# Attention's turns in another order: the copied logits, the position sums, the statistics and a quarter of a product

## What was changed

In VectorE's list the logits and positions (`read_routed`) are copied out between the two row maxima of turn 0, where they stood behind both; the position sums move from turn 0 to the end of the turn 3 before it (SLOT 36 becomes 35), with two waits of GpSimd renumbered to match; the `bn_stats` of turn 1 moves into turn 2, behind the subtraction of the low half; and the small steps of turn 3 are put in another order. In ScalarE's list the exponential of the logits moves from between the two exponentials of turn 1 to the end of turn 0. In TensorE's list the first of the four quarters of the output product moves in front of the eight transposes of turn 1. No operation is added or taken away.

```diff
@@ -442,7 +442,7 @@
     QT = 4
     QUADS = 2 * HEADS
     STEPS = QUADS * QT
-    DIFF, TURN, LOW, VALUE, BACK, SQUARE, OUT, GATE, ROUTE, HIT, PLACE, SLOT = 1, 2, 3, 6, 9, 10, 24, 28, 30, 31, 32, 36
+    DIFF, TURN, LOW, VALUE, BACK, SQUARE, OUT, GATE, ROUTE, HIT, PLACE, SLOT = 1, 2, 3, 6, 9, 10, 24, 28, 30, 31, 32, 35
     VALUE_TILES = [(0, 1, 2, 3), (4, 5, 6), (7,)]
     HALF_TILES = TILES // 2
     LOADS_QK = 8
@@ -706,6 +706,8 @@
                     pe_gate(pe, b, jl, mode)
                 if piece == 3 and live(mode, jl, OUT):
                     pe_turn_x1(pe, b, jl)
+                if piece == 1 and live(mode, jl, OUT):
+                    pe_product(pe, b, jl, 0, 1)
                 if live(mode, jl, TURN):
                     j = STEPS * b + jl - TURN
                     pe.wait_ge(diff_done, j + 1)
@@ -718,7 +720,7 @@
                             start=c <= HALF_TILES, stop=c < HALF_TILES or c == TILES - 1)
                     last.then_inc(t_done, 1)
                 if piece == 1 and live(mode, jl, OUT):
-                    pe_product(pe, b, jl)
+                    pe_product(pe, b, jl, 1, KD)
                 if piece == BACK % QT and live(mode, jl, BACK):
                     qn, _ = quad(b, jl, BACK)
                     pe.wait_ge(out_t_done, qn + 1)
@@ -769,13 +771,14 @@
                 last = nc.tensor.transpose(ps_m[:, h * P : h * P + P], normed[:, h, :], ident[:])
             last.then_inc(at_done, 1)
 
-        def pe_product(pe, b, jl):
+        def pe_product(pe, b, jl, first, end):
             n, _, _ = tile(b, jl, OUT)
             pe.wait_ge(weight_step, 3)
             pe.wait_ge(at_lo_done, n + 1)
-            for e in range(KD):
+            for e in range(first, end):
                 last = split_product(nc, ps_m[:], (heads_t[0][:, e, :], heads_t[1][:, e, :]), (wo[0][:, e, :], wo[1][:, e, :]), e == 0, e == KD - 1)
-            last.then_inc(y_done, 1)
+            if end == KD:
+                last.then_inc(y_done, 1)
 
         def pe_turn_x1(pe, b, jl):
             n, k, _ = tile(b, jl, OUT)
@@ -823,13 +826,8 @@
                     nc.scalar.copy(wo[0][:], wo_raw[:]).then_inc(setup_act, 1)
                     nc.scalar.copy(gate[:, :, 0, :], gate_raw[:]).then_inc(setup_act, 1)
                 if live(mode, jl, 0):
-                    exp(act, b, jl, 0)
-                if piece == 1 and live(mode, jl, GATE):
-                    act.wait_ge(lmax_done, n)
-                    wait_past(act, route_step, ROUTE_STEPS * (n - 1))
-                    nc.scalar.activation(score_exp[:], routed[:, LOGITS], ACT.Exp, bias=logit_max[:], accum_out=score_sum[:]).then_inc(score_done, 1)
-                if live(mode, jl, 0):
-                    exp(act, b, jl, 1)
+                    for s in range(2):
+                        exp(act, b, jl, s)
                 if piece == 3 and live(mode, jl, OUT):
                     act.wait_ge(xt_done, n + 1)
                     wait_past(act, gate_done, n)
@@ -855,6 +853,10 @@
                     act.wait_ge(raw_done, qn + 1)
                     wait_past(act, square_done, STEPS * b + jl - SQUARE)
                     nc.scalar.activation(square_junk[:], raw[:, par, t, h, :], ACT.Square, scale=VD**-0.5, accum_out=squares[:, par, t, h : h + 1]).then_inc(square_done, 1)
+                if piece == 0 and live(mode, jl, GATE):
+                    act.wait_ge(lmax_done, n)
+                    wait_past(act, route_step, ROUTE_STEPS * (n - 1))
+                    nc.scalar.activation(score_exp[:], routed[:, LOGITS], ACT.Exp, bias=logit_max[:], accum_out=score_sum[:]).then_inc(score_done, 1)
                 if piece == 2 and live(mode, jl, OUT):
                     act.wait_ge(ln_done, n + 1)
                     wait_past(act, x1_stored[k % 2], 2 * DMA * pair)
@@ -893,20 +895,20 @@
                     dve.wait_ge(at_hi_done, n + 1)
                     nc.vector.tensor_tensor(heads_t[1][:], ps_m[:].rearrange("p (h t) -> p h t", t=P), heads_t[0][:].bitcast(F32), ALU.subtract).then_inc(at_lo_done, 1)
                 if piece == 2 and live(mode, jl, OUT):
+                    dve.wait_ge(sum_done, n + 1)
+                    nc.vector.bn_stats(stats[:], summed[:]).then_inc(stats_done, 1)
                     dve.wait_ge(stats_done, n + 1)
                     wait_past(dve, ln_done, n)
                     dve.sem_inc(held, 1)
                     nc.vector.bn_aggr(mean_var[:], stats[:]).then_inc(mv_done, 1)
                 if live(mode, jl, 0):
                     row_max(dve, b, jl, 0)
-                    row_max(dve, b, jl, 1)
-                if piece == 0 and live(mode, jl, SLOT):
-                    dve.wait_ge(hit_pos_done, tile(b, jl, SLOT)[0] + 2)
-                    nc.vector.tensor_reduce(pos_k[:], hit_pos[:], AX.X, ALU.add).then_inc(pos_k_done, 1)
                 if piece == 0 and live(mode, jl, GATE):
                     read_routed(dve, n - 1, live(mode, jl, PLACE))
                 elif piece == 0 and live(mode, jl, PLACE):
                     read_last_positions(dve)
+                if live(mode, jl, 0):
+                    row_max(dve, b, jl, 1)
                 if piece == 2 and live(mode, jl, ROUTE):
                     dve.wait_ge(score_done, r + 1)
                     wait_past(dve, chosen_done, r)
@@ -926,24 +928,26 @@
                     nc.vector.tensor_reduce(logit_max[:], routed[:, LOGITS], AX.X, ALU.max, negate=True).then_inc(lmax_done, 1)
                 if piece == 2 and live(mode, jl, ROUTE):
                     nc.vector.reciprocal(score_inv[:], score_sum[:]).then_inc(route_step, 1)
+                if piece == 3 and live(mode, jl, PLACE):
+                    see_mask(dve)
                 if piece == 3 and live(mode, jl, HIT):
                     dve_hit(dve, b, jl)
-                    h, at, _ = tile(b, jl, HIT)
-                    dve.wait_ge(route_step, ROUTE_STEPS * h + 3)
-                    dve.wait_ge(entry_free, h + 1)
-                    nc.vector.tensor_scalar(entry[at % QT][:, :, 1], top_val[:, 0:TOPK], score_inv[:], None, ALU.mult).then_inc(route_step, 1)
                 if piece == 1 and live(mode, jl, OUT):
                     dve.wait_ge(y_done, n + 1)
                     dve.wait_ge(x_loaded[k % 2], DMA * (pair + 1))
                     wait_past(dve, x1_done, n)
                     nc.vector.tensor_tensor(summed[:], ps_m[:], x_in[k % 2][:], ALU.add).then_inc(sum_done, 1)
-                    dve.wait_ge(sum_done, n + 1)
-                    nc.vector.bn_stats(stats[:], summed[:]).then_inc(stats_done, 1)
                 if piece == 3 and live(mode, jl, OUT):
                     dve.wait_ge(xt_hi_done, n + 1)
                     nc.vector.tensor_tensor(x1_t[:, 1], ps_m[:].rearrange("p (h t) -> p h t", t=P), x1_t[:, 0].bitcast(F32), ALU.subtract).then_inc(xt_lo_done, 1)
-                if piece == 3 and live(mode, jl, PLACE):
-                    see_mask(dve)
+                if piece == 3 and live(mode, jl, SLOT):
+                    dve.wait_ge(hit_pos_done, tile(b, jl, SLOT)[0] + 2)
+                    nc.vector.tensor_reduce(pos_k[:], hit_pos[:], AX.X, ALU.add).then_inc(pos_k_done, 1)
+                if piece == 3 and live(mode, jl, HIT):
+                    h, at, _ = tile(b, jl, HIT)
+                    dve.wait_ge(route_step, ROUTE_STEPS * h + 3)
+                    dve.wait_ge(entry_free, h + 1)
+                    nc.vector.tensor_scalar(entry[at % QT][:, :, 1], top_val[:, 0:TOPK], score_inv[:], None, ALU.mult).then_inc(route_step, 1)
                 if mode == "last":
                     dve_front(dve, jl)
 
@@ -1032,7 +1036,7 @@
         def pool_hit_pos(pool, n):
             pool.wait_ge(routed_done, n + 2)
             pool.wait_ge(hit_step, HIT_STEPS * (n + 1))
-            pool.wait_ge(pos_k_done, n + 1)
+            wait_past(pool, pos_k_done, n)
             nc.gpsimd.tensor_tensor(hit_pos[:], hit[:], routed[:, POS].unsqueeze(1).to_broadcast([P, TOPK, EXPERTS]), ALU.mult).then_inc(hit_pos_done, 1)
 
         def pool_choose(pool, n, par):
@@ -1052,7 +1056,7 @@
             par, four = at % 2, at % QT
             done = SLOT_STEPS * n
             pool.wait_ge(chosen_done, n + 1)
-            pool.wait_ge(pos_k_done, n + 2)
+            pool.wait_ge(pos_k_done, n + 1)
             pool.sem_inc(held, 1)
             nc.gpsimd.tensor_scalar(over[:], pos_k[:], float(CAP), BIG, ALU.is_ge, ALU.mult).then_inc(slot_step, 1)
             nc.gpsimd.tensor_scalar(first_slot[:], chosen[par][:], float(CAP), None, ALU.mult).then_inc(slot_step, 1)
```

## What the kernel has to compute

```python
scores = jnp.einsum('bhtd,bhsd->bhts', q, k) / SCALING      # 8 heads of 64: 4 pairs
probs = jax.nn.softmax(scores, axis=-1).reshape(b, H, 2, t, t)
diff = probs[:, :, 0] - lam * probs[:, :, 1]
attn = jnp.einsum('bhts,bhsd->bhtd', diff, v)
attn = attn * jax.lax.rsqrt(jnp.mean(attn * attn, axis=-1, keepdims=True) + EPS) * subln_weight
x = _layernorm(x + attn.transpose(0, 2, 1, 3).reshape(b, t, e) @ wout.T)
logits = xf @ gate_w.T                                      # 64 experts
gate_vals, idx = jax.lax.top_k(softmax(logits), 6)
pos = jnp.take_along_axis(jnp.cumsum(onehot, axis=0) - 1, fe[:, None], axis=1)[:, 0]
keep = pos < 128                                            # capacity of an expert
# then the experts and the shared experts, and the second residual and layer norm
```

## Where the time went without the edit

| | |
|---|---|
| median of three runs | 3486.84 us |
| the profiled execution, its own time | 3488.26 us |
| its span | 3486.5 us |
| TensorE busy | 3214.8 us (92%) |
| VectorE busy | 2489.2 us (71%) |
| ScalarE busy | 1950.5 us (56%) |
| GpSimd busy | 1313.0 us (38%) |
| from 1600 to 2000 us: TensorE, VectorE, ScalarE, GpSimd busy | 375.77, 365.90, 318.60, 254.38 us |

### Its profile

How to read it: one execution, slowest core, us unless ns; L and a number is a source line. 1 busy time by engine, 2 the same in 40 slices (tenths; PEclk the granted TensorE clock), 3 DMA queues, 4 the chain that set the end, 5 groups by cost and what they waited for, 6 DMA issues and landing times. The chain is left out here.

```text
span 3486.5 us, 57165 instructions
## 1 busy us (share of the span) xinstructions
PE 3214.8 (92%) x17154; PEld 2546.8 (73%) x17154; DVE 2489.2 (71%) x3749; ACT 1950.5 (56%) x3427; POOL 1313.0 (38%) x2153
## 2 busy tenths in 40 slices
PE   8999995899999999999999997859999999999998
PEld 6888883567667776767767675648888878888876
DVE  6767775799899898989999896325555555555544
ACT  2222223788788787878788785314444444444434
POOL 0000000026666666666666666642222222222222
PEclk9999996999999999999999999989999999999999
DMA  6666666456566665656566565236777777777775
GB/s 247 223 228 224 223 227 174 113 139 176 156 164 161 158 168 156 168 153 175 156 164 162 158 167 168 95 99 193 213 207 210 208 210 217 210 206 218 215 247 205
DMA packets 339104, 641.55 MB, mean 184 GB/s; under 512 B 39008, under 2 KB 137888, under 8 KB 335024
## 3 DMA queue, kind: packets, MB, share of 16 engines
q1 hardware_dynamic: 301152, 574.51, 53.8%
q0 software_dynamic: 34112, 47.45, 7.5%
q10 hardware_dynamic: 3600, 16.78, 1.2%
HBM read 422.90 MB, written 215.94 MB: 183 GB/s over the span
## 5 line engine op out<-in xcount | busy, mean ns | idle before, releaser
L987 DVE TENSOR_REDUCE att_neg_max<-att_ps_s 128x1 f32<-128x1024 f32 x512 | 599.9, 1213 | 54.5 <-PE att_ps_s L760 54.3
L877 ACT ACTIVATE sh_plain_room<-att_ps_s,att_neg_max 128x1024 f32<-128x1024 f32 x512 | 570.2, 1115 | 120.0 <-DVE att_neg_max L987 96.8
L760 PE MATMUL att_ps_s<-sh_room 64*128 64x512 f32 x3072 | 439.6, 419 | 73.3 <-ACT sh_plain_room L877 38.7
L1075 POOL DMA_INDIRECT slots<-att_entry,att_slot x384 | 394.6, 1028 | 155.0 <-issue 99.9
L760 PEld LDWEIGHTS att_ps_s<-sh_room 64*128 64x128 f32 x3072 | 285.9, 190 | 184.1 <-issue 143.2
L86 PE MATMUL exp_ps_ab<-sh_room 128*128 128x512 f32 x792 | 322.9, 408 | 13.7 <-DVE exp_z L220 8.6
L923 DVE SCALAR_TENSOR_TENSOR sh_plain_room<-sh_plain_room,att_weight 128x1024 f32<-128x1024 f32 x256 | 326.3, 1275 | 0.0
L716 PE MATMUL att_ps_t<-att_ident,sh_plain_room 128*128 128x128 f32 x2048 | 296.4, 279 | 27.7 <-ACT sh_room L815 18.7
L1598 POOL DMA_INDIRECT total<-exp_ye,exp_rows x64 | 107.4, 1679 | 555.8 <-ACT exp_ye L1467 442.4
L88 PE MATMUL exp_ps_ab<-sh_room 128*128 128x512 f32 x792 | 311.3, 393 | 0.0
L87 PE MATMUL exp_ps_ab<-sh_room 128*128 128x512 f32 x792 | 310.8, 392 | 0.0
(11 more groups left out here) (279 smaller groups left out, 7984.2 us busy)
## 6 DMA issues: line engine op xcount, KB each, us to landing
sh_plain_room<-in_w_t SPq DMA_DIRECT2D x64, 1408.0 KB, 6.3
sh_room<-k_parts SPq DMA_DIRECT2D x260, 256.0 KB, 5.3
sh_room<-v_parts SPq DMA_DIRECT2D x64, 1024.0 KB
sh_room<-q_parts SPq DMA_DIRECT2D x260, 128.0 KB, 4.8
v_parts<-proj_v_out SPq DMA_DIRECT2D x64, 512.0 KB, 3.3
x_parts<-att_x_t SPq DMA_DIRECT2D x64, 512.0 KB, 2.9
sh_plain_room<-in_w_t SPq DMA_DIRECT2D x64, 512.0 KB, 4.3
sh_room<-x_parts SPq DMA_DIRECT2D x15, 2048.0 KB, 12.7
```

Source lines behind the costliest of these rows:

```text
L760: last = nc.tensor.matmul(ps_s[s][:, cols], q_buf[q % 2][rows, q_part, q_cols], k_buf[q % 2][rows, k_part, cols], start=m == 0, stop=m == 2)
L877: nc.scalar.activation(prob[s][i][:], ps_s[s][:], ACT.Exp, bias=neg_max[:, s, i : i + 1], accum_out=total).then_inc(exp_done[s], 1)
L987: nc.vector.tensor_reduce(neg_max[:, s, i : i + 1], ps_s[s][:], AX.X, ALU.max, negate=True).then_inc(max_done[s], 1)
L1075: nc.gpsimd.indirect_dma_start(slots, bass.IndirectOffsetOnAxis(ap=slot[four][:, c : c + 1], axis=0), entry[four][:, c, :], None, bounds_c ...
```

## Forecast, written ahead of the run

In turns 3 and 0 the loop of scores, maxima and exponentials was taken as just as tight as TensorE, the fullest engine. +0.55 us a tile over 62 tiles, +34 us, less 15 us: about +20 us, 3506 us, range 3450 to 3535.

## Measured

New time over old: 1.0075, so slower.

The changed kernel takes 3512.95 us (median of 5 runs, 3508.0 to 3514.91), the kernel before 3483.71 us in the same comparison. The ratio is 1.0075, with a 95% interval from 1.0063 to 1.0086: slower by 0.75%, or some 26 us; the two medians are 29 us apart. The profiled execution took 3511.69 us, its span is 3510.0 us.

What follows compares the result with a forecast made beforehand.

Steps and rivals of the forecast that it cites:

- the main cause: Turn 0: position sums and copies on VectorE delay the second exponential by 0.94 us, the next scores by about 0.7 us.
- Two of the smaller terms, those of turns 1 and 2: Attention turns 1 and 2: +0.05 and -0.2 us a tile in the sum, beside +0.7 us.
- 0.26 us of slack: Turn 0: without the copy wait, the next scores could start only 0.26 us sooner, as the second exponential ends then.
- TensorE's wait for the copied logits: TensorE's head transposes: 0.59 us, 33.3 us in 50 tiles; scores behind them could start only 0.26 us sooner.
- Turn 1: Quarter product waits for VectorE's late low half; the 0.24 us before the second four transposes isn't won; +0.05 us a tile.
- The step that failed: Turn 2: VectorE's statistics, put behind the subtraction, free the transposes, 0.23 us; -0.2 us a tile in the sum.
- GpSimd's normalization of the heads: GpSimd: position sums one turn earlier let it scatter some 3 us sooner, and so normalize sooner.
- ScalarE's waits for it: ScalarE's wait for GpSimd's normalization, 13.2 us in 12 cases, goes; over eight batches some 15 us gained.
- The prediction's sum: Attention, per token tile: +0.7 +0.05 -0.2 = +0.55 us, times 62 tiles = +34 us, before GpSimd's waits.

## Afterwards

### Why the prediction was right

Attention runs in rounds of four turns, 0 to 3. The forecast was 3506 us, about 20 us above the kernel before, with the loss in turn 0 of each round. Measured were 3512.95 us: 29 us above the kernel before by the medians, 26 us (0.75%) by the ratio. The time lies in the range of 3450 to 3535 us, and the direction and the main cause were right. Two of the smaller terms, those of turns 1 and 2, had the wrong sign, and one effect was not seen; that the sum came out near the measured time is in part because these misses cancel.

- The main cause is VectorE's list in front of the second exponential of turn 0. The position sums (0.54 us) stood ahead of both row maxima and the copies of logits and positions (0.21 and 0.28 us) between them, and both serve later stages: the loop of scores, maxima, exponentials and next scores doesn't need them in this turn. The prediction took the second exponential to come 0.94 us later and the turn to grow by 0.7 us after 0.26 us of slack. In medians the exponential ended 0.81 us later in the turn, and the turn grew from 5.83 to 6.54 us, by 0.71 us: the delay was smaller and the slack only 0.10 us, and the two misses cancel. With both steps put back in the changed kernel the turn took 5.87 us and the kernel 3479.3 us, against 3483.12 us before: the whole loss gone. With the sums alone back the turn took 6.10 us (kernel 3496.44 us), with the copies alone back 6.22 us (3494.76 us).
- That TensorE's wait for the copied logits, 33.3 us in 50 rounds, would be worth little was right: it went to zero from 700 to 2000 us, and the scores' wait for the exponential grew there from 11.1 to 71.5 us. The wait had lain beside the second exponential. With the copies put back behind both maxima TensorE waited 0.59 us for them again, and the turn was 0.32 us shorter all the same.
- Turn 1 was forecast at +0.05 us, on the ground that the quarter of the output product, now ahead of its transposes, would have to wait for the low half of the heads. It did wait, 0.14 us, but that is less than the 0.24 us that it fills, and the turn fell by 0.09 us. With the quarter product put back, turn 1 took 6.55 us instead of 6.47 us, but turn 2 was 0.07 us shorter, and the kernel took 3515.4 us: the quarter is worth nothing either way.
- The step that failed is turn 2: the statistics behind the subtraction were to free the transposes and save 0.2 us. It grew by 0.11 us. From 700 to 2000 us the transposes waited 0.5 us in 2 cases for VectorE's subtraction, and 6.2 us in 26 cases before, but now 0.24 us a round for ScalarE's copy of the other half, so the gain was zero: with the sums and copies put back and the statistics left in their new place, turn 2 took 6.11 us, just as before.
- What was not seen is where the 0.11 us and another 0.1 us in turn 3 come from. As forecast, GpSimd's normalization of the heads comes 3.0 us earlier in the round, because GpSimd gets the position sums earlier: with the sums put back it comes late again. As forecast, too, ScalarE's waits for it are gone, though not by this alone: with both VectorE steps put back the turns 3 that had waited took 5.79 us, where they took 6.3 us before. What was not forecast is that the multiplication of 128x512 in this normalization then runs beside VectorE's steps in SBUF: VectorE's weight step of turn 3 took 0.74 us instead of 0.22 us, and that of turn 2, beside GpSimd's product of hits and positions, 0.44 us (medians). With GpSimd's two larger steps held back until the scores of their turn were done, the weight step took 0.22 us throughout, turns 2 and 3 took 6.11 and 5.44 us, and the kernel 3501.61 us. So this interference costs the changed kernel about 11 us. Over the 54 rounds of turns 36 to 251 the turns 3 fell by 9.4 us in sum, and without the interference by 13.9 us, which is about the 15 us that the removed waits were forecast to give.
- The prediction's sum is +0.55 us a tile, and the medians of the four turns give about 0.77 us (0.71 - 0.09 + 0.11 + 0.04). The effects also depend on each other: with the two moves of sums and copies alone in the kernel before, the kernel took 3503.73 us, 20.5 us more than before, and turns 2 and 3 did not grow. The 9 us more of the changed kernel need the other moves as well. By the traces these are the moved statistics, which take slack in VectorE's list that had hidden GpSimd's interference: the weight step of turn 3 begins 0.25 us into the turn without them and 0.55 us with them. The statistics were not moved alone, so this last point is argued.

### What to carry to other kernels

A visible wait on the fullest engine is worth only what stands between its end and the next thing that this engine would have to wait for; look for the loop through the other engines (here scores, maxima, exponentials, scores) before counting it. In the list of an engine that feeds such a loop, small steps for a later stage belong behind the step that the loop waits for, even when their own consumer waits visibly. And a step that comes earlier on a side engine meets other instructions than before: check the mean time of small steps in the rows before and after, since a count that stays and a mean that grows point to interference.

### What the runs showed of the hardware

VectorE and GpSimd held each other up. VectorE's weight step, 128 numbers with two tensor inputs in SBUF, took 0.22 us alone and 0.75 us when it began inside GpSimd's 128x512 multiplication, ending with it to 0.01 us. The multiplication took 1.04 us alone and 1.61 us when it began inside VectorE's 128x1024 difference, 0.71 us before the end of that. Beside row maxima, which read PSUM, the multiplication took 1.04 us and the maxima (1.2 us each) were not longer. The Trainium skill, SBUF — State Buffer, section "Who interferes with whom", says that a VectorE instruction with two SBUF inputs contends with a GpSimd instruction that reads SBUF, and calls the contention an exclusive lock. For these large instructions the traces here agree: both directions of it are in the numbers above.

Not every overlap of this kind costs time. In the kernel before, the weight step ran 52 times wholly inside GpSimd's power step of 128x1, whose span was up to 1.6 us, and never took more than 0.23 us.

A very small step of GpSimd was held up as well. In the kernel before, its step of 128x6 that computes the first slot began inside VectorE's difference in 55 of 64 tiles and took a mean of 1.07 us there; the changed kernel has it elsewhere, and there it takes 0.25 us. From 700 to 2000 us, before and after:

```profile
L1058 POOL TENSOR_SCALAR att_first_slot<-att_chosen 128x6 f32<-128x6 f32 x50 | 53.7, 1074 | 4.0
```

```profile
L1062 POOL TENSOR_SCALAR att_first_slot<-att_chosen 128x6 f32<-128x6 f32 x49 | 12.1, 247 | 3.9
```

A statistics step and the aggregation that reads it, put next to each other on VectorE, left 0.18 us of idle time between them in 51 rounds (9.2 us in all), where the kernel before had other steps between the two and no such wait.
